# A graph and feed-forward kernel: 12 of 25 tiles of x come transposed, 36 chunks are gathered raw, and the order is listed anew

## The edit

TensorE now transposes tiles 0 to 11 and 24 of x itself, and ScalarE copies them out of PSUM; the 12 tiles from 12 to 23 are loaded transposed as before, and issued later. Three batches (36 chunks) are gathered raw, not two. VectorE counts the edges between its statistics of x; the checks come next, then the later begins of dense windows, then the statistics of the first raw batch, and the flag last. The units at the end are a pair (G7), one tile (G8) and 181 nodes (G9), where they were two pairs and 53 nodes. The order is listed anew with other ranks and durations (a few of the durations are shown). Core of the diff:

```diff
-RAW_BATCHES = 2
+RAW_BATCHES = 3
+LAID = 3
...
-GATHERED += [Unit("G", i, 2 * i - 1, 2, PAIR, (2 * i - 1) * P) for i in range(1, 9)]
-GATHERED += [Unit("G", 9, G_TILES, 1, HALF, G_TILES * P)]
+GATHERED += [Unit("G", i, 2 * i - 1, 2, PAIR, (2 * i - 1) * P) for i in range(1, 8)]
+GATHERED += [Unit("G", 8, 15, 1, P, 15 * P), Unit("G", 9, 16, 2, P + HALF, 16 * P)]
...
-UNIT_ORDER = "G0 D0 G1 G2 D1 G3 G4 D2 G5 G6 G7 D3 G8 G9"
+UNIT_ORDER = "G0 G1 G2 D0 G3 D1 G4 D2 G5 G6 G7 D3 G8 G9"
...
+        laid_x = dense_flat[:, 0:KD * LAID * 4 * P].rearrange("p (g k n) -> p g k n", g=LAID, k=KD)
+        checks = dense_flat[:, KD * LAID * 4 * P:KD * LAID * 4 * P + COLS + 2 * N_CHECK]
+        away, crowded = checks[:, 0:COLS], checks[:, COLS:COLS + N_CHECK]
+        falling = checks[:, COLS + N_CHECK:COLS + 2 * N_CHECK]
...
+        LAID0 = 7 - LAID
-        x_t = dense_flat[:, 0:KD * N_NODES].rearrange("p (k n) -> p k n", k=KD)
-        product_ps = [build_ps, gathered_ps, dense_ps] + u.hid_ps
+        x_t = u.h1[:, :, :].rearrange("p (r k) n -> p r k n", k=KD)
+        product_ps = [build_ps, gathered_ps, dense_ps]
...
-            load_columns(0)
...
-            for g in range(1, len(groups)):
-                load_columns(g)
...
+            def load_laid(g):
+                c = slice(groups[g][0] * P, sum(groups[g]) * P)
+                act.dma_start(laid_x[:, g - LAID0, :, :], x_cols.rearrange("(k p) n -> p k n", p=P)[:, :, c]
+                              ).then_inc(s_laid_x[g - LAID0], 16)
+
+            def copy_x(p):
+                _, _, n = pairs[p]
+                act.wait_ge(s_x_turned, p + 1)
+                if p >= 3:
+                    act.wait_ge(s_product, p - 2)
+                act.activation(x_t[:, p % 3, :, 0:n * P], by_half(u.hid_ps[p % 2])[:, :, 0:n * P],
+                               ACT.Copy).then_inc(s_x_copied, 1)
...
+            DEVIATIONS = (0, 2, 3, 5, 6, 7, 9)
+            LAID_AT = (0, 1, 3)
             for p, (g, t0, n) in enumerate(pairs):
-                if t0 == groups[g][0]:
-                    deviations(g)
-                scale_product(p)
-                if t0 + n == sum(groups[g]):
-                    store_table(g)
-            row_deviation(0)
+                if g < LAID0:
+                    copy_x(p)
+                if p in LAID_AT:
+                    load_laid(LAID0 + LAID_AT.index(p))
+                if p in DEVIATIONS:
+                    deviations(DEVIATIONS.index(p))
+                if p:
+                    scale_product(p - 1)
+                    if t0 == groups[g][0]:
+                        store_table(g - 1)
+                if p == 11:
+                    row_deviation(0)
+            scale_product(len(pairs) - 1)
+            store_table(len(groups) - 1)
...
+            def turn_x(p):
+                g, t0, n = pairs[p]
+                if t0 == groups[g][0]:
+                    pe.wait_ge(s_x[g], 16 if groups[g][1] == 4 else 32)
+                if p >= 2:
+                    pe.wait_ge(s_x_copied, p - 1)
+                for i in range(n):
+                    for k in range(KD):
+                        last = pe.transpose(by_half(u.hid_ps[p % 2])[:, k, i * P:(i + 1) * P],
+                                            x_sb[:, t0 + i, k * P:(k + 1) * P], ident[:, :])
+                last.then_inc(s_x_turned, 1)
...
+            pe.wait_ge(s_const, 6)
+            turn_x(0)
             for p in range(len(pairs)):
+                if p + 1 < len(pairs) and pairs[p + 1][0] < LAID0:
+                    turn_x(p + 1)
                 multiply_x(p)
-                if p == 3:
+                if p == 1:
                     count(0)
+                elif p == 4:
+                    count(1)
+                elif p == 7:
+                    count(2)
                 elif p == 8:
                     edge_bases()
-            for v in range(1, len(DENSE)):
-                count(v)
-            pe.wait_ge(s_const, 6)
-            pe.wait_ge(s_fault, 1)
-            pe.transpose(u.mid_ps[0:1, 0:P], fault[:, :], ident[:, :]).then_inc(s_fault_t, 1)
+                elif p == 9:
+                    count(3)
+                elif p == 11:
+                    pe.wait_ge(s_fault, 1)
+                    pe.transpose(u.mid_ps[0:1, 0:P], fault[:, :], ident[:, :]).then_inc(s_fault_t, 1)
...
             statistics(1)
+            begin_windows(0)
             statistics(2)
-            begin_windows(0)
+            count_smaller(1)
             statistics(3)
+            statistics(4)
+            count_smaller(2)
             edge_floats()
-            statistics(4)
             statistics(5)
             edge_places()
+            count_smaller(3)
             statistics(6)
-            for v in range(1, len(DENSE)):
-                count_smaller(v)
             edge_faults()
-            choose_path()
             for v in range(1, len(DENSE)):
                 begin_windows(v)
             row_statistics(0)
+            choose_path()
...
-            ("dve", "gates", 1.3 * T, lambda: needs(of("norm"))),
+            ("dve", "gates", 0.1 + 1.63 * T, lambda: needs(of("norm"))),
...
-                offer(needs(at("select", b), row, at("windows", b - 1) if b else 0.0), RANKS["batch"], ("batch", b), 1.6)
+                offer(needs(at("select", b), row, at("windows", b - 1) if b else 0.0), RANKS["batch"], ("batch", b), 0.124 * batch_size(b))
...
-                      RANKS["onehot"], ("onehot", i), 0.65)
+                      RANKS["onehot"], ("onehot", i), 1.05)
```

More of the change, by code:

```diff
@@ L146 @@
 STATS_BEHIND = 3
-UNIT_ORDER = "G0 D0 G1 G2 D1 G3 G4 D2 G5 G6 G7 D3 G8 G9"
[L151 to L157, removed]
+UNIT_ORDER = "G0 G1 G2 D0 G3 D1 G4 D2 G5 G6 G7 D3 G8 G9"
+RANKS = {"open": 5, "near": 0.11, "behind": 1.91, "dve_behind": 0.71, "act_behind": 1.12, "hurry": 0,
+         "batch": 6.55, "rawturn": 10.05, "rawlin": 25.43, "merge": -8.1, "windows": 12.29,
+         "built": 2.83, "rowstd": -31.82, "rawxt": -5.21, "rawout": -0.53, "low": 28.92, "select": -8.0,
+         "select_late": 41.67, "place": 0.58, "records": 9.15, "onehot": 3.72, "rowstats": 5.39,
+         "rowshifts": -2.86}
+BUILD_RANKS = (5.39, -1.77, -15.52, 4.63)
+MULT_RANKS = (20.51, 27.02, -2.21, 12.52)
 GATHER_US = 1.285
@@ L166, in schedule @@
     lag = {"pe": 0.35, "act": 0.12, "dve": 0.12, "sp": 2.2}
-    free = {"pe": 35.0, "act": 37.0, "dve": 42.0, "sp": 48.0}
+    free = {"pe": 35.0, "act": 36.5, "dve": 40.0, "sp": 53.0}
     order = {e: [] for e in free}
     cold = 0.0
-    done, units, left = {("load", 0): 26.0, ("load", 1): 40.0, ("records", 0): 36.0, ("select", 0): 38.0, ("place", 0): 38.5}, [], {}
+    done, units, left = {("load", 0): 26.0, ("load", 1): 40.0, ("records", 0): 33.5, ("select", 0): 38.0, ("place", 0): 38.5}, [], {}
     done.update({("begin", v): 28.5 for v in range(1, len(DENSE))})
@@ L200, in gathered_end @@
     def gathered_end(b):
-        return max(35.5, 4.0 + 1.254 * BATCH * RAW_BATCHES) if b < RAW_BATCHES else land(b)
+        return max(38.5, 4.0 + 1.254 * BATCH * RAW_BATCHES) if b < RAW_BATCHES else land(b)
     def placed(batches):
@@ L224, in unit_steps @@
             summed = lambda: of("merge")
-            first = [("pe", "merge", sum(0.43 * len(b) for _, b in merges_of(u)),
+            first = [("pe", "merge", sum(0.45 * len(b) for _, b in merges_of(u)),
                       lambda: needs(placed(mine), at("place", mine[-1]),
@@ L234, in unit_steps @@
              lambda: needs(summed(), of("bias"), prior("residual", one), prior("finish", two))),
-            ("act", "std", 0.55, lambda: needs(of("residual"))),
+            ("act", "std", 0.6, lambda: needs(of("residual"))),
             ("dve", "norm", 0.06 + 0.35 * T, lambda: needs(of("std"), prior("turn", one), prior("gates", one))),
-            ("pe", "turn", 0.3 * T, lambda: needs(of("norm"), prior("turned", one))),
+            ("pe", "turn", 0.27 * T, lambda: needs(of("norm"), prior("turned", one))),
             ("act", "xt", 0.55 * half + 0.06, lambda: needs(of("turn"), prior("l1c", one))),
-            ("pe", "l1a", 1.85 * half, lambda: needs(of("xt"), prior("h2", one))),
-            ("dve", "gates", 1.3 * T, lambda: needs(of("norm"))),
+            ("pe", "l1a", 1.81 * half, lambda: needs(of("xt"), prior("h2", one))),
+            ("dve", "gates", 0.1 + 1.63 * T, lambda: needs(of("norm"))),
             ("dve", "route", 0.4, lambda: needs(of("gates"))),
@@ L244, in unit_steps @@
             ("act", "h1a", 0.8 * half + 0.1, lambda: needs(of("l1a"), prior("l2", one))),
-            ("pe", "l1b", 1.85 * half, lambda: needs(of("l1a"), prior("h2", one))),
+            ("pe", "l1b", 1.81 * half, lambda: needs(of("l1a"), prior("h2", one))),
             ("act", "gex", 0.2, lambda: None if of("rank") is None else of("rank") - 0.9),
@@ L248, in unit_steps @@
             ("act", "h1b", 0.8 * half + 0.1, lambda: needs(of("l1b"), of("h1a"))),
```

(45 more changed lines are left out.)

## What the kernel has to compute

```python
x = x + _L0_gnn_ref(_layernorm(x), src, dst, edge_weight, W, b)
x = x + _L0_ffn_ref(_layernorm(x)[None], ...)[0]

def _L0_gnn_ref(features, edge_src, edge_dst, edge_weight, W, b):
    msgs = features[edge_src] * edge_weight[:, None]
    agg = jax.ops.segment_sum(msgs, edge_dst, num_segments=3125)
    return jnp.einsum('ni,oi->no', agg, W) + b
```

## Where the time went without the edit

| | |
|---|---|
| median time of 3 runs | 417.17 us (417.12 to 418.44) |
| profiled execution: its time, its span | 417.15 us, 415.1 us |
| TensorE (PE) busy | 357.3 us, 86% |
| GpSimd (POOL) busy | 277.1 us, 67% |
| VectorE (DVE) busy | 274.9 us, 66% |
| ScalarE (ACT) busy | 199.2 us, 48% |
| mean granted TensorE clock | 0.959 of full speed |
| DMA, mean over the span | 132 GB/s |

### One profiled run, no edit

How to read it: one execution, slowest core, us unless ns; L and a number is a source line. 1 busy time by engine, 2 the same in 40 slices (tenths; PEclk the granted TensorE clock), 3 DMA queues, 4 the chain that set the end, 5 groups by cost and what they waited for, 6 DMA issues and landing times.

```text
span 415.1 us, 7970 instructions
## 1 busy us (share of the span) xinstructions
PE 357.3 (86%) x2295; PEld 283.2 (68%) x2295; DVE 274.9 (66%) x1175; ACT 199.2 (48%) x542; POOL 277.1 (67%) x294
## 2 busy tenths in 40 slices
PE   3993067676997878979999999999999999999975
PEld 2782055465786756768787988686878877867654
DVE  5457999787326998990196960188968772756871
ACT  1554089578102797950089960233584332242441
POOL 7772377777777777777277777777777777776000
PEclk9997578879999999989999999999999999999999
DMA  7999288444444444553143433343434434344001
GB/s 266 365 377 322 42 260 245 104 102 105 122 110 103 106 104 105 116 117 108 46 120 103 122 105 111 103 128 101 129 102 130 128 113 128 101 135 128 6 13 36
DMA packets 56267, 54.67 MB, mean 132 GB/s; under 512 B 33353, under 2 KB 45280, under 8 KB 56224
## 3 DMA queue, kind: packets, MB, share of 16 engines
q0 software_dynamic: 13536, 36.98, 30.5%
q1 hardware_dynamic: 36816, 10.44, 10.9%
q10 hardware_dynamic: 5872, 6.74, 4.7%
HBM read 47.65 MB, written 6.48 MB: 130 GB/s over the span
## 4 chain that ended last, share of the span: by engine, by line
PE 51%; SPq 25%; DVE 12%; issue 8%; ACT 2%; DMA 1%; DVEq 0%
PE agg_ps L1170 14%; SPq L713 14%; PE hid_ps L1200 11%; PE window_ps L1105 5%; PE tok_ps L1249 5%; PE agg_ps L1141 3%; SPq L686 3%; DVE high_node L1569 3%; PE tok_ps L1247 2%; PE hid_ps L1213 2%; PE hid_ps L1209 2%; SPq L708 2%; DVE gate_x L1628 2%; SPq L701 2%; PE build_ps L1159 2%
## 5 line engine op out<-in xcount | busy, mean ns | idle before, releaser
L819 POOL DMA_INDIRECT rows<-normalised_rows,src_all x258 | 251.2, 974 | 97.6 <-issue 90.4
L1170 PE MATMUL agg_ps<-xn_all,dense 128*128 128x256 f32 x350 | 80.3, 385 | 0.0
L1170 PEld LDWEIGHTS agg_ps<-xn_all,dense 128*128 128x128 f32 x350 | 66.7, 193 | 10.3 <-issue 0.8
L981 ACT ACTIVATE h<-hid_ps,b_sb 128x256 f32<-128x256 f32 (+2 forms) x84 | 32.7, 441 | 57.3 <-PE hid_ps L1200 57.1
L902 ACT ACTIVATE low_1h<-iota,lo_f 128x128 f32<-128x128 f32 x182 | 57.7, 394 | 4.2 <-DVE wn_f L1545 3.9
L1569 DVE TENSOR_SCALAR high_node<-iota,hi_f,own_w 128x125 f32<-128x125 f32 x182 | 49.3, 354 | 2.8 <-PE agg_ps L1159 2.2
L1200 PE MATMUL hid_ps<-xt,ew_sb 128*128 128x256 f32 (+2 forms) x224 | 48.1, 359 | 0.0
L1200 PEld LDWEIGHTS hid_ps<-xt,ew_sb 128*128 128x128 f32 x224 | 38.0, 190 | 6.3 <-issue 2.1
L1628 DVE CUSTOM_DVE_ANT_0 gate_x<-xn,gate_w_sb,gate_b_sb 128x256 f32<-128x256 f32 x100 | 42.0, 483 | 0.3
L1159 PE MATMUL build_ps<-high_node,low_1h 128*128 128x125 f32 x184 | 26.8, 292 | 16.0 <-ACT low_1h L906 9.0
L1105 PE MATMUL window_ps<-rows,select 128*32 128x256 f32 x564 | 38.5, 403 | 0.1
(11 more groups left out here) (167 smaller groups left out, 525.9 us busy)
## 6 DMA issues: line engine op xcount, KB each, us to landing
rows<-normalised_rows,src_all POOLq DMA_INDIRECT x258
dense<-in_x_cols ACTq DMA_DIRECT2D x6, 512.0 KB, 11.7
x_sb<-in_x SPq DMA_DIRECT2D x6, 512.0 KB, 16.9
normalised_rows<-xn_all ACTq DMA_DIRECT2D x6, 512.0 KB, 10.2
records<-in_rec SPq DMA_DIRECT2D x184, 1.5 KB, 4.7
out<-y SPq DMA_DIRECT2D x11, 256.0 KB
x_sb<-in_x SPq DMA_DIRECT2D x3, 256.0 KB, 4.8
gate_w_sb<-in_gate_w SPq DMA_DIRECT2D x1, 512.0 KB
```

What stands on the lines that cost most here:

```text
L819: pool.indirect_dma_start(rows[:, b % RING * BATCH + pos, :], None, table[:, :], bass.IndirectOffsetOnAxis(ap=src_all[:, c:c + 1], axis=0) ...
L981: last = act.activation(u.h1[:, m, 0:tok], by_half(u.hid_ps[k % 2])[:, m % 2, 0:tok], ACT.Relu, bias=b1_sb[:, m:m + 1])
L1170: last = pe.matmul(dense_ps[0:r, t * D:(t + 1) * D], dense[:, h, t * P:t * P + r], xn_all[:, h, :], start=(h == 0 and t == 0), stop=(h == ...
```

## Forecast, written ahead of the run

It took GpSimd's gathers and TensorE's list behind the flag to set the end; 417.2 less 7 (earlier begin) and 4 (idle time), plus 1.5 (third batch) and 1 (tail), gave 408.7; expected 408.5 us, within 401 to 414.5.

## On the chip

Faster: a run takes 3.1% less time than it did.

The kernel after takes 404.16 us as the median of 4 runs (403.49 to 405.41), beside 417.14 us for the kernel before in the same comparison. The ratio is 0.9686 with a 95% interval of 0.9655 to 0.9717: 13 us, 3.1%, faster. The profiled executions differ as much: spans of 415.1 and 402.2 us.

The account below looks back on a forecast made before the run.

Parts of the forecast that it names:

- The sum: Whole-kernel forecast: 417.2 - 7 - 4 + 1.5 + 1 = 408.7 us; faster was given chance 0.85.
- idle time in the middle: TensorE's mid-kernel idle time: earlier rows and the new order should close about 4 us of it.
- The early begin: Start of TensorE's list: begins near 46.5 us instead of 53.4, about 7 us won, all on the path.
- The third raw batch: GpSimd's gap from 34 to 46.6 us: 12 gathers fill it; table gathers end near 371, not won at the end.
- The costs: Third batch's turning and multiplying: 1.5 us on TensorE, 5 us more of VectorE; last unit: about 1 us more tail.
- The longer last unit: End of the kernel: a last unit of 181 nodes adds about 1 us of tail.
- The way to the other side: VectorE, loaded with third-batch statistics, delays one-hot factors and selectors; early start lost, tail added: 420 us; slower had chance 0.10.

## Review

### Why the prediction came out near the time, and where its steps were wrong

The prediction was 408.5 us, within 401 to 414.5; the time was 404.16 us. The direction and the range held. The sum, 417.2 - 7 - 4 + 1.5 + 1, did not have its weights in the right places. With the first stage of before put back into the kernel after, the new list (its order and its units) and the third raw batch by themselves took the time from 417.87 to 405.59 us, 12.3 us less, where the sum had 4 us of gain and 2.5 us of costs. The new first stage, which the sum had at 7 us, gave some 1.4 us on top, with overlapping intervals. It is luck that these two errors, of opposite sign, left the sum within 4.3 us of the time.

**The main cause is the new list, with the third raw batch to feed it.** With the new order alone (old first stage, two raw batches, old units) the kernel took 413.13 us beside 417.87; with the new units as well 409.37 beside 417.9, ratio 0.9802, well over half of the whole gain; with the third raw batch as well, 405.59 us. In the trace of the new order alone, TensorE is busy for 97.1 us between 100 and 200 us, where it was busy for 87.6 before, with about as many gathers. What went away are waits for VectorE, above all for the turned gate weights (7.2 us before, 0.7 us with the new order). Part of this was lost again behind 200 us, where TensorE came to wait for gathered rows. The old list was made with durations that were too short for VectorE: 1.3 us per tile for the gates, where eight products of two tiles run from 134.68 to 137.93 us in the trace of before, 1.63 us per tile; and 0.65 us for a group of four one-hot factors that takes 1.10 us. Engines go through such a list in order, so one step that isn't ready holds all behind it. The Trainium skill (Trainium Architecture — The Big Picture, section Inside one NeuronCore) states that each engine has its own instruction stream, and that they synchronize only through semaphores. The trace agrees: TensorE stood for up to 2.4 us at steps that waited for VectorE. Whether the measured durations, the new ranks in the scheduler or the new order of units did more was not taken apart, so the short durations are a likely reason and not a shown one. The prediction gave 4 us to idle time in the middle, for earlier rows and new order together; this term was mis-sized.

**The early begin: the mechanism was there, its worth was not.** The step said that the list would begin near 46.5 us, and that all 7 us lay on the path. It began at 46.35. But with the whole first stage of before put back into the kernel after, the list began at 51.23 us and the kernel took 405.59 us, some 1.4 us more; with only the counts and checks put back, 51.41 us and 405.9 us. By the traces, what lies on the path behind the begin is a chain of record loads on SyncE's queue, 0.74 us each (24% of the chain that ended last in after): 5.1 us of earlier begin made the block that VectorE needs at 172 us come to be used 0.9 us earlier, and TensorE's wait before 176 us grew to 5.55 us, from 2.02 us with the counts and checks put back. With the old first stage, the loads of records that begin at 59.39 us in after began at 60.23 us, so this chain was hardly later to start. With the old list, the early first stage alone gave about 4 us (ratio 0.9908).

**The third raw batch: its gathers were sized about right, and its worth at the end was denied.** The step said that 12 gathers would move into the gap (they did: table gathers from 50.7 to 367.0 us, not 49 to 371), and that this would not be won at the end. When the kernel after gathered only two batches raw, with the rest unchanged, it took 410.67 us instead of about 404, and TensorE waited for rows for 8.4 us, in one case for 5.25 us at 80 us; the trace of after shows no such wait. The step took TensorE as the old list had left it, nearly full from 200 us on, with no wait for rows in the trace. In the three runs with the new list and two raw batches, the gathers are the chain that ended last (GpSimd 61 to 62% of the span, and 20% for the gaps between gathers); with the third batch TensorE and SyncE's queue are (51% and 24% in after). The third raw batch with the old list was not tried. With the new list, the early begin needs the third batch: without the third batch, first stage and list together (410.67 us) are no better than the list with the old first stage (409.37 us). The third batch gained some 3.8 us with the old first stage too (409.37 to 405.59 us), though there the intervals overlap.

**The costs.** TensorE's busy time rose by 1.0 us in all and VectorE's by 3.8, but this mixes all parts of the change. Between runs that differ by the third raw batch alone, VectorE's rose by 5.9 us (272.8 to 278.7, with the new first stage) and by 5.2 us (273.0 to 278.2, with the old one), as predicted; TensorE's rose by 0.5 us in the one pair and fell by 1.1 us in the other, so its 1.5 us is not shown. The longer last unit was booked at +1 us of tail. From the last gather to the end it is 35.2 us in after and 33.1 us in before, which looks like +2; but with the new order, the new units made the kernel faster by about 0.6%, so the sign of this term is in doubt, and the two intervals overlap. Part of this 0.6% may be a lower clock of TensorE at the end of the run with the old units (the last section has its rows).

**The way to the other side**, VectorE too loaded to keep an early start, did half happen: part of the early start was lost, by the traces to the record loads and not to the third batch's statistics. Without the third batch the new first stage gained nothing over the old one (410.67 against 409.37 us).

The shares in order, by ratio to before: new order 0.9859, and new units 0.9802, and third raw batch 0.9731, and first stage 0.9686. They depend on the order in which the parts are put in, and neighbouring intervals overlap; the first step and the sum are clear of noise. In the other order the ratios are: first stage 0.9908, and the list 0.9855, and third raw batch 0.9686. There the list adds only 0.5%, with overlapping intervals, and the third raw batch 1.7%, clear of noise. The kernel after with the old list alone was not run.

### What to carry to other kernels

Compare the durations that a list is scheduled with against the trace: on an engine that goes through its list in order, a step that takes longer than listed holds back all steps behind it. What this is worth by itself is not shown here, as durations and ranks changed together. In this kernel an earlier start was worth only what the slowest feeder behind it let through; before booking one, look for the queues (gathers, small loads) that the engine will catch up with, and feed those too. An account of idle time from two traces doesn't say which part of a change earned it; a run with one part alone does.

### What the runs showed of the hardware

Where nothing holds it back, a gather of 128 rows is issued every 1.25 us in these traces (0.95 us busy and 0.30 us between, raw or from the table); 282 of them at this pace would keep GpSimd for some 350 us, an estimate. The larger pace of the table gathers of before, 1.305 us, holds one wait of 7.2 us until TensorE had used the rows of an earlier gather, about half of the difference; in the rest, single gathers took up to 1.5 us.

In the run with the new order and the old units, TensorE's granted clock fell from 1.00 to 0.50 near 404 us, in the last unit of 53 nodes, after matmuls of 53 columns and a wait of 0.59 us. The stretch (its length, busy us of PE, PEld, DVE, ACT and POOL, then clock, DMA share, GB/s) and the timeline of that run:

```profile
405.00:410.00 5.00, 3.29 (x9) 1.42 (x9) 0.81 (x3) 0.39 (x2) 0.00 (x0) 0.50 0.04 10
```

```profile
399.98 1.03 PE L1252 MATMUL tok_ps<-ew_sb,h 128*128 128x256 f32 x4
...
406.77 1.91 PE L1252 MATMUL tok_ps<-ew_sb,h 128*53 128x256 f32 x4
```

Four matmuls that took 1.03 us at full clock took 1.91 us at 0.50. With 181 nodes in the last unit and the rest the same, the same four took 1.03 us to the end. This is one execution each. The profile of before ends with the same matmuls of 53 nodes and the same waits, and there the clock stayed at 1.00; with the new first stage alone, which ends so too, it was 0.50 from 405 to 406 us. So 53 nodes at the end do not by themselves decide it. The Trainium skill (TensorE: Matmul & The Clock Gate, section Part 1: The HAM clock gate) lists an idle state of the clock at 1.2 GHz and a busy one at 2.4 GHz; the 0.50 and 1.00 of these stretches agree.
